# A four-layer graph network: the attention steps in six chunks in place of five

**Trace summary.** The page is one execution under the profiler, slowest core; times in us unless marked ns, Lnnn a source line. Parts: engine busy times, 40 slices in busy tenths (PEclk is TensorE's granted clock), DMA queues, the critical chain, the costliest instruction groups (busy, mean ns, idle before and its releaser), DMA issues. The chain is left out here.

```text
span 3277.2 us, 50407 instructions
## 1 busy us (share of the span) xinstructions
PE 2007.1 (61%) x14885; PEld 1582.5 (48%) x14885; DVE 1991.5 (61%) x4751; ACT 647.4 (20%) x1544; POOL 1633.4 (50%) x1676
## 2 busy tenths in 40 slices
PE   3399898998875460936864426174439435575654
PEld 2277676676643350835754325164425224454542
DVE  5455777877776721845876505254588426687876
ACT  0211553627374110000000200000007311111101
POOL 0077545453400057777750377777710377777700
PEclk9699999999996655555555556576669656687887
DMA  1277666665523052745640235364524645565530
GB/s 34 87 216 219 173 175 166 171 169 147 152 71 103 3 156 54 219 110 157 176 132 35 73 88 153 77 173 124 136 64 196 230 145 156 176 193 173 179 126 20
DMA packets 348353, 443.13 MB, mean 135 GB/s; under 512 B 50485, under 2 KB 262691, under 8 KB 344131
## 3 DMA queue, kind: packets, MB, share of 16 engines
q1 hardware_dynamic: 281538, 274.50, 27.1%
q0 software_dynamic: 66560, 165.39, 19.5%
HBM read 330.30 MB, written 109.40 MB: 134 GB/s over the span
## 5 line engine op out<-in xcount | busy, mean ns | idle before, releaser
L763 POOL DMA_INDIRECT rows<-gat_table,idx_src x832 | 816.9, 982 | 467.5 <-issue 246.8
L1240 POOL DMA_INDIRECT rows<-rel_src_table,idx_src x416 | 403.2, 969 | 479.3 <-DMA stash<-rows 213.6
L713 DVE TENSOR_TENSOR acc<-acc,psum 128x136 f32 (+1 forms) x1248 | 370.4, 297 | 169.0 <-DVE acc L713 45.4
L691 PE MATMUL psum<-rows,wide_a 128*128 128x136 f32 x1664 | 365.9, 387 | 51.4 <-issue 27.0
L691 PEld LDWEIGHTS psum<-rows,wide_a 128*128 128x128 f32 x1664 | 317.3, 276 | 62.9 <-issue 34.1
L915 POOL DMA_INDIRECT x_nodes<-typed_table,idx_typed x212 | 204.4, 964 | 215.5 <-DMA h_t_spill<-h_t 151.2
L870 PE MATMUL psum<-dst_parts,onehot_t 128*128 x2496 | 253.5, 178 | 33.1 <-issue 15.9
L586 PE MATMUL psum<-ident,h_nodes 128*104 128x128 f32 (+3 forms) x80 | 19.8, 414 | 403.0 <-DVE h_nodes L844 388.9
L1330 DVE TENSOR_TENSOR acc<-acc,psum 128x344 f32 x416 | 211.8, 509 | 81.2 <-PE psum L1415 56.8
L837 DVE TENSOR_TENSOR h_nodes<-rows,psum 128x128 f32<-128x128 f32 (+4 forms) x16 | 7.8, 520 | 410.2 <-DMA rows<-gat_table,idx_src 410.2
L870 PEld LDWEIGHTS psum<-dst_parts,onehot_t 128*128 128x128 bf16 x2496 | 213.5, 104 | 87.2 <-issue 40.2
(11 more groups left out here) (396 smaller groups left out, 3704.1 us busy)
## 6 DMA issues: line engine op xcount, KB each, us to landing
wide_a<-hot_rows SPq DMA_DIRECT2D x208, 256.0 KB
stash<-rows SPq DMA_DIRECT2D x104, 256.0 KB
loaded<-stash SPq DMA_DIRECT2D x104, 256.0 KB
hot_rows<-wide_a SPq DMA_DIRECT2D x104, 256.0 KB
onehot_t<-hot_t_rows SPq DMA_DIRECT2D x208, 128.0 KB
typed_table<-ring SPq DMA_DIRECT2D x25, 1024.0 KB, 3.9
edge_row<-dst_rows SPq DMA_DIRECT2D x104, 128.0 KB
edge_row<-relation_rows SPq DMA_DIRECT2D x104, 128.0 KB
```

Source lines behind the costliest of these rows:

```text
L691: last = nc.tensor.matmul(f.stages[n % len(f.stages)][:, (u % 2) * f.width:(u % 2 + 1) * f.width], f.onehot[:, q % HOT_RING, u, :], f.valu ...
L713: nc.vector.tensor_tensor(c.acc[:, windows[u], :], c.acc[:, windows[u], :], f.stages[n % len(f.stages)][:, (u % 2) * f.width:(u % 2 + 1) * ...
L763: nc.gpsimd.indirect_dma_start(out=rows[:, q % GAT_RING, u, 0:GAT_ROW], out_offset=None, in_=table[:, :], in_offset=bass.IndirectOffsetOnA ...
L1240: nc.gpsimd.indirect_dma_start(out=f.rows[:, r, u, :], out_offset=None, in_=table[:, :], in_offset=bass.IndirectOffsetOnAxis(ap=c.idx_src[ ...
```

**Old kernel.**

| what | value |
|---|---|
| median of 3 runs | 3279.5 us (3271.85 to 3285.49) |
| the profiled execution | 3279.03 us, its span 3277.2 us |
| TensorE, matrix products | 2007.1 us busy, 61% |
| VectorE | 1991.5 us busy, 61% |
| GpSimd | 1633.4 us busy, 50% |
| ScalarE | 647.4 us busy, 20% |
| mean DMA rate | 135 GB/s |
| gathers of layers 1 and 2 (line 763) | 832, 982 ns mean |
| gathers of layer 0 (line 1240) | 416, 969 ns mean |
| gathers of layer 3 (line 915) | 416, 964 and 975 ns mean |

**Task.**

```python
h = jnp.maximum(_layernorm(x, axis=-1), 0.0)
...
alpha = jax.nn.leaky_relu(s_src[src] + s_dst[dst], negative_slope=0.2)
alpha = alpha * edge_weight[:, None]
amax = jnp.zeros((N, H), dtype=alpha.dtype).at[dst].max(alpha)
alpha = jnp.exp(alpha - amax[dst])
asum = jnp.zeros((N, H), dtype=alpha.dtype).at[dst].add(alpha)
alpha = alpha / (asum[dst] + 1e-08)
out = jnp.zeros((N, H, C), dtype=h.dtype).at[dst].add(h[src] * alpha[:, :, None])
```

**Change tried.** The list of chunk sizes is replaced. The sum stays at 416 steps; the first two chunks stay as they are. There is one chunk more, and so one softmax more and one border between chunks more in each of the four layers, and the last chunk has 24 steps (6 groups) where it had 40 (10 groups).

```diff
-CHUNK_STEPS = (104, 104, 96, 72, 40)
+CHUNK_STEPS = (104, 104, 88, 60, 36, 24)
 CHUNK_AT = tuple(sum(CHUNK_STEPS[:k]) for k in range(len(CHUNK_STEPS)))
 CHUNKS = tuple(zip(CHUNK_AT, CHUNK_STEPS))
 N_CHUNKS = len(CHUNKS)
```

**Estimate beforehand.** GpSimd's gathers bound layers 1 to 3 until the last gather, VectorE alone behind it, and TensorE layer 0. The terms +12 +1 −7 +9 +3 gave +18 us, for 3298 us, range 3281 to 3314 us.

**After the run.** Run time went up by 0.7%.

| kernel | median of its runs | range |
|---|---|---|
| before | 3282.48 us, 6 runs | 3271.85 to 3285.49 us |
| after | 3304.14 us, 6 runs | 3299.73 to 3306.87 us |

The ratio of after to before is 1.007, with a 95% interval of 1.0054 to 1.0086: the change made the kernel slower by 0.7%. The profiled execution of after has a span of 3300.4 us against 3277.2 us, so the two traces differ by 23.2 us, about as much as the medians do (21.7 us).

A forecast was written before the change was run, and what follows sets the result against it.

The forecast's parts named there:

- layer 0: Layer 0, bound by TensorE: six row groups move beside a softmax at about 6 us instead of 4.5; about 12 us lost.
- the preparation: Preparing the steps, ahead of the layers: costs some 3 us more.
- layer 1: Behind layer 1's last gather: the end comes at 57 to 60 us, 58 before; nothing gained, +1 us in the sum.
- the rest: Layers 2 and 3, at −7 and +9 us, and the stretches between layers, which had no term.
- a bare part: In layer 0, added beside the six moved row groups; no size of its own, within the about 12 us lost.
- layer 2: Layer 2's end, at 2.25 us a group of sums: VectorE is late by little, about 7 us gained.
- Layer 3: Behind layer 3's last gather: the 36-step chunk starts 31 us late, end at 79 us instead of 70; 9 us lost.
- The strongest way to the other side: Every added softmax hides; four groups come off each layer's end, 43 us, for 3237 us; faster by over 0.5% 0.07.

**Why the prediction was right in its sum and wrong in some of its terms.**

The prediction gave 3298 us, 18 us more than before, within 3281 to 3314 us; measured were 3304.14 us, 21.7 us more than the kernel before beside it, and 23.2 us between the traces. The direction and the size were right. The terms were not all right: layer 0 was 11.9 us too low and the preparation 4.0 us too low, layer 1 was 6.7 us too high, and the rest 4.0 us too high. That they cancelled to 5.2 us is in part luck. A layer is counted here from its first gather to its last sum; a row group is the scoring of four steps of the next chunk.

- **The main cause: one more softmax in layer 0, which nothing hides.** Layer 0 went from 877.0 to 900.9 us. With only layer 0's last two chunks joined again, 36 and 24 to 60 steps, the kernel took 3286.66 us, 9.5 us more than the kernel before beside it instead of 21.7 us more, and layer 0 took 887.8 us; in the part of layer 0 where alone the two kernels differ, 155.6 us instead of 172.4, 16.8 us less. The softmax that the change adds there takes 16.3 us when it runs alone, so it is paid in full. With five chunks that end in 24 steps layer 0 took 875.1 us: the short last chunk is not what costs it. With the six row groups that stand beside this softmax moved to the sums behind it, that part of layer 0 took 0.5 us more: where they stand is not what costs it either. The other 5 us that layer 0 lost behind its second softmax are not assigned to a cause; traces of the same work differed by that much.
- **Layer 0 was predicted at +12 us and came out at +23.9 us.** The prediction said that six row groups move beside a softmax at 6 us each instead of 4.5, and that a bare part is added. The 6 us held: the softmax took 33.5 us with five row groups in it, and the sixth, just ahead of it, 4.1 us, so 6.3 us a group. The 4.5 us failed: over the whole layer the sums' stretches lost five row groups and became only 9.4 us shorter, 1.9 us each. One reason shows in sums that ran alone: 6, 9, 10, 15 and 20 groups took 23.5, 33.5, 37.6, 54.8 and 72.3 us, by estimate 3.5 us a group and 2.6 us for each chunk's start, and the change adds one such start. No price measured was as high as 4.5: 2.8 us a row group when the chunks were joined, 3.6 when six were put beside nine groups of sums.
- **Layers 1 and 2 gain, but less than four groups of sums.** The prediction said that the smaller chunks leave less gather time to hide a softmax, so that layer 1 gains nothing (+1 us) and layer 2 gains 7 us. Layer 2 gained 7.6 us. Layer 1 gained 5.7 us: the mechanism is as put, and VectorE's waiting for gathered rows fell by 38.6 us in the two layers together, but the loss was sized too high. VectorE began the 36-step chunk 15.3 us after that chunk's own last gather (1715.43 against 1700.1 us), not 18, and the last two softmaxes took 12.1 and 11.4 us instead of about 13.5 each.
- **Layer 3 was predicted at 9 us lost and lost 7.7 us, about half of it another way.** The prediction put the whole loss behind the last gather, from 70 to 79 us. There the trace has 73.1 us before and 76.7 us after, 3.6 us more. Another 4.1 us came from the gathers, which the prediction took to run at GpSimd's own rate: during the 60-step chunk's softmax GpSimd waited 10.96 us for VectorE to free a slot, where before it waited 2.64 and 1.22 us at the 72-step chunk's. That the sum of the two is near 9 us is luck. What held is that the softmaxes of eight heads hardly shrink, 17 us with 36 or 24 steps and 18 us with 40 (a round of eight scans takes 2.59 us with 24 steps as with 72), and that the 36-step chunk's softmax begins late: 29.2 us after its own rows were gathered, where 31 had been counted.
- **The preparation was predicted at 3 us and cost 7.0 us.** VectorE's extra tables and borders took 2.3 us; the products on TensorE ahead of them ended 5.3 us later, 2.5 us of it in 16 products that are the same in both kernels and ran at a lower granted clock (last section).
- **The strongest way to the other side,** that every added softmax hides and 43 us come off, happened nowhere in full: layers 1 and 2 together gave 13.3 us, not the 20 us that the prediction counted for their eight groups of sums. For a group of layer 1 it counted 2.75 us there and 3.05 us elsewhere; the last six took 17.6 us, 2.94 us each.

The six terms as measured, +7.0, +23.9, -5.7, -7.6, +7.7 and -2.1 us between the stretches, make the 23.2 us by which the spans differ.

**What to carry to other kernels.**

Cutting a pipeline's last piece smaller only pays in those stages where the added piece's fixed work is hidden, so ask stage by stage what the engine that does the fixed work waits for: here it waited for gathers in layers 1 and 2, which gained 5.7 and 7.6 us, and had no such wait in layer 0, which lost 23.9 us. Where an operation's time goes by the row and not by the number of rows, a smaller piece is no cheaper, and pieces that shrink too fast make the last ones queue behind each other. When work is moved from beside one thing to beside another, price both places by what the limiting engine there saves, not by the work's own length.

**What the runs showed of the hardware that was not expected.**

TensorE's clock rose later in the preparation in every kernel with six tables than in those with five. These are TensorE's timeline and windows of before, at the products that make the chunk tables (line 309) and those that follow (line 315):

```profile
74.23 7.70 PE L309 MATMUL psum<-nat,pick 98*104 98x128 f32 x40 [8.24 <-DVEq L258]
81.86 5.85 PE L315 MATMUL psum<-pick,ends 98*128 98x416 f32 x16
```

```profile
80.00:90.00 10.00, 7.71 (x31) 4.46 (x29) 1.91 (x6) 0.00 (x0) 0.00 (x0) 0.98 0.00 0
```

And these are the same of after:

```profile
73.82 10.88 PE L309 MATMUL psum<-nat,pick 98*104 98x128 f32 x48 [8.23 <-DVEq L258]
84.63 8.34 PE L315 MATMUL psum<-pick,ends 98*128 98x416 f32 x16
```

```profile
80.00:90.00 10.00, 10.00 (x30) 6.06 (x29) 0.00 (x0) 0.00 (x0) 0.00 (x0) 0.52 0.00 0
```

Line 315 has the same 16 matmuls and took 8.34 us instead of 5.85. From 80 to 90 us the granted clock was 0.98 before, near the upper of its two levels (2.4 GHz), and 0.52 after, near the lower (1.2 GHz); TensorE had been idle for 8.2 us ahead of line 309 in both. The Trainium skill, "TensorE: Matmul & The Clock Gate", section "What's actually happening", says that the throttled level is the resting one and that activity releases it; the trace agrees in that the clock was 0.50 from 70 to 80 us, around the end of that idle time, and rose later. In the kernel with five chunks that end in 24 steps the clock from 80 to 90 us was 0.92 and line 315 took 5.86 us; in the two others with six tables it was 0.50 and 8.4 to 8.5 us. Why the rise came later there was not tried.

The granted clock also goes with the different times that the same work in layer 0 took in different kernels. These are layer 0's second softmax with its row groups, in after and in the kernel with layer 0's last chunks joined, which do the same work there:

```profile
513.20:552.30 39.10, 33.66 (x351) 27.06 (x350) 28.25 (x80) 7.39 (x19) 25.93 (x26) 0.96 0.65 175
```

```profile
516.60:558.80 42.20, 36.77 (x351) 29.31 (x350) 28.38 (x80) 7.41 (x19) 24.91 (x25) 0.87 0.62 166
```

Over all five traces, such softmaxes of layer 0 (60 to 104 steps, six row groups in the window) took 38.4 to 39.1 us where the mean granted clock was 0.96, 40.1 to 40.9 us where it was 0.91 or 0.92, and 41.5 to 42.2 us where it was 0.87. What made the clock fall longer in some of them is not shown.
